# Threshold search by ratios for eight rounds, then by added steps from a table

## The chip, the cores and the metric

The kernel runs on one core of a Trainium2 chip. The metric is the device time of one execution in microseconds (us). Three runs of the kernel before gave 2688.05 us in the median, from 2686.79 to 2696.35.

## The reference

Four graph layers run one after the other on x (2048 rows of 512) with an adjacency matrix of 2048 x 2048. The change touches only the first layer. Cut to what matters there:

```python
for s in range(2):
    logits = (Xa @ W1) @ W2 @ (Xa @ W3).T              # 2048 x 2048
    # per row: softmax, sort, keep the largest entries until their sum reaches 0.9,
    # softmax over what is kept, zero elsewhere
    A  = keep_until_0_9(logits)
    Xf = R @ Xf                                        # R from the adjacency matrix
    Xa = A @ Xa
    Z  = Z + Xf @ U1[s] + Xa @ U2[s]
y = layernorm(X + Z) * gamma + beta
```

The kernel does not sort. For a row it searches by bisection for the threshold t at which the sum of all entries not below t is 0.9 of the row's total.

## The kernel before

`graph_phase` computes the first layer. The 2048 rows lie in 16 tiles of 128 rows (one row per partition) and 2048 columns; a step s of 0 or 1 is one turn of the loop above, so there are 32 searches, each of `BISECT_STEPS` = 21 rounds. One round reads the whole tile of exponentials and compares a sum with a goal.

The work of each engine is a list written out by hand (`ORDER`), and each engine goes through its own list in order; semaphores tie the lists together. In the lists `scores` is the product that makes a tile's logits (TensorE), `max` its row maximum (VectorE), `exp` the exponentials (ScalarE), `mask` the pass that sets entries below the threshold to zero (VectorE), `tr` a transpose of the masked tile (TensorE), `pt` the copy of it out of PSUM (ScalarE), `mm` the product with Xa (TensorE), `xa` its copy out of PSUM with the row scale (ScalarE), and `rel` the product with the adjacency matrix. `kq`, `uy`, `ue` are the small products behind `xa`.

The 16 searches of a step are shared out:

- VectorE takes the tiles 1 to 4, 6 to 9 and 11 to 13 in batches (`BATCHES`), with the next trial values prepared by GpSimd (`hl`, L600 and L601), and tile 15 alone. A round of VectorE is `rnd`: a pass per tile (L659), a comparison (L661), and the choice of the next trial (L665 for a batch, L672 with L655 for the single tile).
- ScalarE takes the tiles 0, 5, 10 and 14 ("lanes"), one after the other, in both steps, and in step 1 also the first 8 rounds of tile 15. A round of ScalarE is `S` (a pass with Sign, L791) and `R`: a pass with Relu (L795) and then five instructions on one number per partition, L796, L797, L798, L799 and L802 (L804 in the last round). Between the rounds stand the copies and scalings that TensorE waits for (L712 and L717), the exponentials (L780) and the diagonals (L878).

The trial value moves by a factor in each round: L799 makes the factor out of the sign of the comparison and two table columns (`spread`, `middle`), L802 multiplies. Every small instruction is chained: `Chain` lets it raise a semaphore that the next one waits for. In step 0 tile 15 is the last tile; its mask and scaling (L682, L688) come ahead of its `tr`, and behind that the `scores` of step 1 begin. In step 1 tile 15 is the last again, and the next phase (`project_phase`) follows it.

## Time and profile before

| what | value |
|---|---|
| median of three runs | 2688.05 us |
| the profiled execution | 2683.22 us |
| span of its trace, first to last instruction | 2681.4 us |
| TensorE matmul, busy | 2493.2 us (93%) |
| VectorE, busy | 2146.4 us (80%) |
| ScalarE, busy | 1564.2 us (58%) |
| GpSimd, busy | 415.7 us (16%) |

The first layer takes the span up to about 1565 us, and the busy shares over the whole span hide that: up to there all three of TensorE, VectorE and ScalarE are over nine tenths busy in most slices, behind it ScalarE has little to do. Times below are counted from the start of the span. Line numbers are those of the kernel before.

### The profile page before, as it was taken

The page shows a single profiled execution, that of the slowest core. Times are in us where ns is not written, and L with a number is a line of the kernel's source. Part 1 is how long each engine was busy: PE and PEld are TensorE (multiplying, and loading weights), DVE is VectorE, ACT ScalarE, POOL GpSimd, SP SyncE. Part 2 cuts the span into 40 slices and gives each one's busy share as a digit, 9 for nine tenths or more (in the row PEclk, how much of TensorE's full clock was granted, in tenths as well). Part 3 has the DMA queues.
Part 4 walks back from the last instruction along what each step waited for, and adds up shares of the span by engine and source line. Part 5 has one row for each costly group of instructions (what it writes and reads, how often), then busy time and mean ns, then how long its engine had stood idle before and what let it go on. Part 6 is the DMA issues. An engine that isn't in the chain of part 4 may idle for free. (4 is left out here: it accounts for less than half of the span.)

```text
span 2681.4 us, 23242 instructions
## 1 busy us (share of the span) xinstructions
PE 2493.2 (93%) x7936; PEld 1099.1 (41%) x7936; DVE 2146.4 (80%) x2433; ACT 1564.2 (58%) x2523; POOL 415.7 (16%) x276
## 2 busy tenths in 40 slices
PE   5899988989886999999999989999999998999999
PEld 2344444444442444444444444444444443222224
DVE  5899999999987999999999966355555556899883
ACT  6999999999429999997998321122222224021202
POOL 0222022245202212231355100000000000000000
PEclk8899999999997999999999999999999998999999
DMA  6413211101100342222221130322222321001202
GB/s 247 159 38 126 63 31 38 49 32 30 38 10 30 95 136 81 74 76 92 76 91 52 32 133 32 106 94 95 93 96 87 102 79 62 32 17 49 88 11 85
DMA packets 140845, 198.06 MB, mean 74 GB/s; under 512 B 14440, under 2 KB 88104, under 8 KB 135344
## 3 DMA queue, kind: packets, MB, share of 16 engines
q1 hardware_dynamic: 140720, 196.50, 22.7%
q8 instruction: 66, 1.08, 0.2%
q14 instruction: 59, 0.48, 0.1%
HBM read 149.76 MB, written 46.17 MB: 73 GB/s over the span
## 5 line engine op out<-in xcount | busy, mean ns | idle before, releaser
L659 DVE SCALAR_TENSOR_TENSOR g_junk<-g_prob,g_next_trial 128x2048 uint8<-128x2048 f32 x462 | 1094.3, 2369 | 15.5
L795 ACT ACTIVATE g_junk_act<-g_prob,g_neg_trial 128x2048 uint8<-128x2048 f32 x176 | 352.0, 2000 | 3.4
L791 ACT ACTIVATE g_junk_act<-g_prob,g_neg_trial 128x2048 uint8<-128x2048 f32 x176 | 352.1, 2001 | 2.1
L600 POOL TENSOR_SCALAR g_met_trial<-g_next_trial 128x4 f32<-128x4 f32 (+1 forms) x126 | 157.3, 1249 | 996.3 <-DVE g_next_trial L665 737.9
L1039 PE MATMUL g_psum<-g_B,g_late_room 128*128 128x512 f32 x512 | 233.5, 602 | 15.3 <-ACT g_late_room L712 10.4
L2164 PE MATMUL e_acc<-e_prob,Wh 128*64 128x512 f32 x1024 | 231.0, 601 | 12.7 <-DVE e_prob L2133 12.7
L2133 DVE SCALAR_TENSOR_TENSOR e_prob<-e_source,reach,edge 128x2048 f32<-128x2048 f32 (+1 forms) x128 | 225.0, 1811 | 20.7 <-PE e_acc L2164 11.1
L601 POOL TENSOR_SCALAR g_next_trial<-g_next_trial 128x4 f32<-128x4 f32 (+1 forms) x126 | 228.4, 1813 | 9.0
L991 PE MATMUL g_psum<-room,g_adj_T 128*128 128x512 f32 x512 | 222.9, 592 | 7.4 <-DMA g_adj_T<-in_adj_t_dram 7.4
L1499 PE MATMUL t_psO<-V,t_PT 128*128 128x512 f32 x512 | 228.0, 593 | 0.8 <-ACT t_PT L1390 0.8
L1480 PE MATMUL t_psL<-hT,Wh 128*128 128x512 f32 x512 | 222.5, 592 | 3.8 <-DVE room L1344 2.4
L1039 PE MATMUL g_psum<-room,g_late_room 128*128 128x512 f32 x480 | 219.7, 604 | 4.4 <-ACT g_late_room L717 4.3
L991 PE MATMUL g_psum<-g_B,g_adj_T 128*128 128x512 f32 x512 | 222.6, 592 | 0.2 <-DMA g_adj_T<-in_adj_t_dram 0.2
L991 PEld LDWEIGHTS g_psum<-room,g_adj_T 128*128 128x128 f32 x512 | 97.1, 190 | 130.5 <-issue 121.5
L1480 PEld LDWEIGHTS t_psL<-hT,Wh 128*128 128x128 f32 x512 | 97.0, 190 | 126.0 <-issue 122.7
L991 PEld LDWEIGHTS g_psum<-g_B,g_adj_T 128*128 128x128 f32 x512 | 97.2, 190 | 123.0 <-issue 122.0
L1039 PEld LDWEIGHTS g_psum<-g_B,g_late_room 128*128 128x128 f32 x512 | 95.2, 192 | 127.1 <-issue 107.2
L2164 PEld LDWEIGHTS e_acc<-e_prob,Wh 128*64 128x64 f32 x1024 | 70.6, 138 | 172.2 <-issue 158.1
L1323 DVE TENSOR_TENSOR t_x_rows<-t_x_rows,t_o_row 128x512 f32<-128x512 f32 x16 | 11.1, 692 | 161.6 <-ACT t_o_row L1427 161.6
L1499 PEld LDWEIGHTS t_psO<-V,t_PT 128*128 128x128 f32 x512 | 93.5, 190 | 101.0 <-issue 99.5
L1039 PEld LDWEIGHTS g_psum<-room,g_late_room 128*128 128x128 f32 x480 | 89.4, 194 | 108.6 <-issue 101.3
L1390 ACT COPY t_PT<-t_psT 128x512 f32<-128x512 f32 x64 | 37.3, 587 | 164.7 <-PE t_psT L1452 164.7
(241 smaller groups left out, 3264.2 us busy)
## 6 DMA issues: line engine op xcount, KB each, us to landing
g_adj_T<-in_adj_t_dram SPq DMA_DIRECT2D x256, 128.0 KB, 2.4
room<-in_adj_dram SPq DMA_DIRECT2D x16, 1024.0 KB, 8.1
room<-in_adj_t_dram SPq DMA_DIRECT2D x16, 1024.0 KB, 6.0
g_late_room<-in_adj_dram SPq DMA_DIRECT2D x12, 1024.0 KB, 5.3
y<-g_late_room SPq DMA_DIRECT2D x32, 256.0 KB, 2.6
g_row_in<-y SPq DMA_DIRECT2D x32, 256.0 KB, 2.9
x<-t_x_rows SPq DMA_DIRECT2D x32, 256.0 KB, 2.5
e_source<-src SPq DMA_DIRECT2D x6, 1024.0 KB, 6.3
```

The source lines that it names most:

```text
L600: nc.gpsimd.tensor_scalar(met_trial[:, k % 2, 0:w], next_trial[:, k % 2, 0:w], hi, None, ALU.mult).then_inc(choices_set, 1)
L601: nc.gpsimd.tensor_scalar(next_trial[:, (k + 1) % 2, 0:w], next_trial[:, k % 2, 0:w], lo, None, ALU.mult)\
L659: chain(nc.vector.scalar_tensor_tensor(out=junk[:, :], in0=row, scalar=at[:, m:m + 1], in1=row, op0=ALU.is_ge, op1=ALU.mult, accum_out=mas ...
L791: chain(nc.scalar.activation(junk_act[:, :], row, ACT.Sign, bias=neg_trial[:, :], accum_out=balance[:, :]))
L795: chain(nc.scalar.activation(junk_act[:, :], row, ACT.Relu, bias=neg_trial[:, :], accum_out=excess[:, :]))
L991: mm = nc.tensor.matmul(bank, adj_T[:, m % RING, jj, :], rows[:, j, :], start=False, stop=(j == NT - 1))
L1039: mm = nc.tensor.matmul(bank, turned, rows[:, j, :], start=(j == 0), stop=(j == NT - 1))
L1390: nc.scalar.copy(out, psT[turn % 2][0:out.shape[0], :]).then_inc(t_emptied, 1)
L1480: mm = nc.tensor.matmul(psL[:, c * 512:(c + 1) * 512], qT[:, k, i * P:(i + 1) * P], hT[:, k, c * 512:(c + 1) * 512], start=(k == 0), stop= ...
L1499: mm = nc.tensor.matmul(psO[:, :], PT[:, (j * CH + c) % 4, n * P:(n + 1) * P], V[:, m, :], start=(m == 0), stop=(m == NT - 1))
L2133: nc.vector.scalar_tensor_tensor(out=tile_of(q, j, e), in0=source_of(p, e)[:, lo:hi], scalar=reach[:, j, h:h + 1], in1=edge[:, j, lo:hi], ...
L2164: mm = nc.tensor.matmul(acc[use % RING][e * HID:(e + 1) * HID, :], head_rows(2 * p + e, j), tile_of(q, j, e)[:, c * C:(c + 1) * C], start= ...
```

## The change

From round 8 on, ScalarE's lanes and the single tile of VectorE don't multiply the trial value by a factor any more but add or subtract a step. The steps are those of a table (`step_size`, 14 columns, filled once), scaled at round 8 by the trial value of that moment (`lane_step`, `row_step`).

- ScalarE, rounds 8 to 19 of a lane: L799 and L802 give way to one instruction that adds sign times step to the trial value. Round 8 gets one more instruction, the scaling of the table's 14 columns. Round 20 keeps two: one shifts the trial, one writes the result. The first eight rounds are as before; so is all of step 1's tile 15 on ScalarE, which has only eight.
- VectorE, tile 15, rounds 8 to 20: the comparison, the choice (L672) and the multiplication (L655) give way to a comparison with a subtraction of 0.5 and one multiply-and-add. Round 8 scales the table too, round 20 has one more multiply-and-add. In step 0 these are 13 of 21 rounds, in step 1 all 13 that VectorE runs.
- The batches, GpSimd's work and all lists of `ORDER` are unchanged. The columns of `spread` and `middle` become 8 each, so 42 fills at the start become 16 and 14.

```diff
--- before.py
+++ after.py
@@ -16,6 +16,7 @@
 EPS = 1e-5
 TOP_P = 0.9
 BISECT_STEPS = 21
+FINE_FROM = 8
 
 
 class Chain:
@@ -294,6 +295,11 @@
     WIDTH = -math.log((1 - TOP_P) / N * 0.99) + 1e-3
     LEAST = (1 - TOP_P) / N * 0.99
     up = [math.exp(WIDTH / 2 ** (k + 1)) for k in range(BISECT_STEPS)]
+    FINE = BISECT_STEPS - FINE_FROM
+    FINE_WIDTH = math.exp(WIDTH / 2 ** FINE_FROM) - 1
+    raised = up[:FINE_FROM] + [1 + FINE_WIDTH / 2]
+    quarter = [FINE_WIDTH / 2 ** (n + 2) / raised[FINE_FROM] for n in range(FINE)]
+    step_values = quarter[:-1] + [-quarter[-1], quarter[-1] + 2.1e-6]
     y1_dram, y2_dram, b0_dram, c_dram, e_dram, q_dram, k_dram = dram
 
     with ExitStack() as scope:
@@ -324,7 +330,9 @@
         met = sb("met", [P, T], I32)
         (neg_trial, goal_2, excess, balance, above_2, lack, reached, factor, n_column) = (
             sb(n, [P, 1]) for n in ("neg_trial", "goal_2", "excess", "balance", "above_2", "lack", "reached", "factor", "n_column"))
-        spread, middle = sb("spread", [P, BISECT_STEPS]), sb("middle", [P, BISECT_STEPS])
+        spread, middle = sb("spread", [P, FINE_FROM]), sb("middle", [P, FINE_FROM])
+        step_size, lane_step, row_step = (sb(n, [P, FINE + 1]) for n in ("step_size", "lane_step", "row_step"))
+        side = sb("side", [P, 1])
         lane_floor = sb("lane_floor", [P, STEPS * NT])
         psum = scope.enter_context(nc.psum_tensor("g_psum", [P, 2 * N], F32))
 
@@ -420,8 +428,8 @@
             slot = 6 + (n - EARLY) // 4
             return prob[:, slot, (n % 4) * 512:(n % 4 + 1) * 512].rearrange("p (k n) -> p k n", k=KT)
 
-        def change(k, sign=1.0):
-            hi = sign * (up[k + 1] if k + 1 < BISECT_STEPS else 1.0 - 2e-6)
+        def change(k):
+            hi = up[k + 1] if k + 1 < BISECT_STEPS else 1.0 - 2e-6
             return hi, hi / up[k]
 
         block = scope.enter_context(nc.Block())
@@ -610,11 +618,12 @@
         @block.vector
         def _(dve):
             chain = Chain(dve, chain_s)
-            for k in range(BISECT_STEPS):
-                last = k + 1 == BISECT_STEPS
-                hi, lo = change(k, -1.0 if last else 1.0)
+            for k in range(FINE_FROM):
+                hi, lo = raised[k + 1], raised[k + 1] / raised[k]
                 nc.vector.memset(spread[:, k:k + 1], (hi - lo) / 2)
                 nc.vector.memset(middle[:, k:k + 1], (hi + lo) / 2)
+            for n, value in enumerate(step_values):
+                nc.vector.memset(step_size[:, n:n + 1], value)
             nc.vector.memset(n_column[:, :], float(N)).then_inc(columns_set, 1)
             for g in range(G):
                 if g:
@@ -647,17 +656,30 @@
                             dve.wait_ge(trial_set, choices + 1)
                         elif begun:
                             dve.wait_ge(floor_set, lane_turn[s, tiles[0]] + 1)
-                            chain(nc.vector.tensor_scalar(floor[:, 0:w], lane_floor[:, first:first + w], -(1 - 5e-7) / up[begun], None,
+                            chain(nc.vector.tensor_scalar(floor[:, 0:w], lane_floor[:, first:first + w], -(1 - 5e-7) / raised[begun], None,
                                                           ALU.mult))
                         else:
                             chain(nc.vector.tensor_scalar(floor[:, 0:w], total[:, first:first + w], LEAST, None, ALU.mult))
-                    if not paired:
-                        chain(nc.vector.tensor_scalar(trial[:, 0:w], floor[:, 0:w], up[k], None, ALU.mult))
+                    if not paired and k <= FINE_FROM:
+                        chain(nc.vector.tensor_scalar(trial[:, 0:w], floor[:, 0:w], raised[k], None, ALU.mult))
+                    if not paired and k == FINE_FROM:
+                        chain(nc.vector.tensor_scalar(row_step[:, :], step_size[:, :], trial[:, 0:1], 2.0, ALU.mult, ALU.mult))
                     at = next_trial[:, k % 2, 0:w] if paired else trial[:, 0:w]
                     for m, tile in enumerate(tiles):
                         row = prob[:, slot_of[s, tile], :]
                         chain(nc.vector.scalar_tensor_tensor(out=junk[:, :], in0=row, scalar=at[:, m:m + 1], in1=row,
                                                              op0=ALU.is_ge, op1=ALU.mult, accum_out=mass[:, m:m + 1]))
+                    if not paired and k >= FINE_FROM:
+                        last = k + 1 == BISECT_STEPS
+                        step = row_step[:, k - FINE_FROM:k - FINE_FROM + 1]
+                        chain(nc.vector.tensor_scalar(side[:, :], mass[:, 0:1], goal[:, 0:1], 0.5, ALU.is_lt if last else ALU.is_ge,
+                                                      ALU.subtract))
+                        if last:
+                            chain(nc.vector.scalar_tensor_tensor(out=trial[:, 0:1], in0=row_step[:, FINE:FINE + 1], scalar=-0.5,
+                                                                 in1=trial[:, 0:1], op0=ALU.mult, op1=ALU.add))
+                        chain(nc.vector.scalar_tensor_tensor(out=floor[:, 0:1] if last else trial[:, 0:1], in0=side[:, :], scalar=step,
+                                                             in1=trial[:, 0:1], op0=ALU.mult, op1=ALU.add))
+                        continue
                     chain(nc.vector.tensor_tensor(met[:, 0:w], mass[:, 0:w], goal[:, 0:w], ALU.is_ge))
                     if paired:
                         choices += 1
@@ -796,6 +818,18 @@
                     chain(nc.scalar.activation(above_2[:, :], balance[:, :], ACT.Identity, bias=n_column[:, :]))
                     chain(nc.scalar.activation(lack[:, :], above_2[:, :], ACT.Identity, scale=neg_trial[:, :], bias=goal_2[:, :]))
                     chain(nc.scalar.activation(reached[:, :], lack[:, :], ACT.Sign, scale=-0.5, bias=excess[:, :]))
+                    if k == FINE_FROM:
+                        chain(nc.scalar.activation(lane_step[:, :], step_size[:, :], ACT.Copy, scale=neg_trial[:, :]))
+                    step = lane_step[:, k - FINE_FROM:k - FINE_FROM + 1] if k >= FINE_FROM else None
+                    if k + 1 == BISECT_STEPS:
+                        chain(nc.scalar.activation(factor[:, :], neg_trial[:, :], ACT.Identity, scale=-1.0,
+                                                   bias=lane_step[:, FINE:FINE + 1]))
+                        nc.scalar.activation(lane_floor[:, n:n + 1], reached[:, :], ACT.Identity, scale=step, bias=factor[:, :])\
+                            .then_inc(floor_set, 1)
+                        continue
+                    if k >= FINE_FROM:
+                        chain(nc.scalar.activation(neg_trial[:, :], reached[:, :], ACT.Identity, scale=step, bias=neg_trial[:, :]))
+                        continue
                     chain(nc.scalar.activation(factor[:, :], reached[:, :], ACT.Identity, scale=spread[:, k:k + 1],
                                                bias=middle[:, k:k + 1]))
                     if k + 1 < lane_rounds[s, i]:
```

## Rows read from the trace of the kernel before

**Rows 1.** Busy time by stretch; columns start:end, length, engines, granted clock, DMA

```profile
80.00:663.40 583.40, 547.28 (x1481) 253.59 (x1482) 569.59 (x590) 559.13 (x889) 170.70 (x114) 0.97 0.19 61
840.00:1500.00 660.00, 629.06 (x1647) 285.43 (x1647) 638.31 (x659) 594.45 (x945) 214.10 (x137) 0.99 0.27 83
```

**Rows 2.** Timeline of ScalarE, end of a lane round; start, duration, engine, line

```profile
1086.39 0.39 ACT L799 ACTIVATE g_factor<-g_reached,g_middle,g_spread 128x1 f32<-128x1 f32 x1
1086.81 0.29 ACT L802 ACTIVATE g_neg_trial<-g_neg_trial,g_factor 128x1 f32<-128x1 f32 x1
1087.14 1.07 ACT L717 COPY g_late_room<-g_psum 128x512 f32<-128x512 f32 x2
```

**Rows 3.** Instructions of L799 alone by stretch (one per lane round); columns as Rows 1

```profile
1020.00:1112.00 92.00, 5.03 (x13) 1.00 0.27 80
1165.00:1220.00 55.00, 3.09 (x8) 1.00 0.18 53
1333.00:1392.70 59.70, 3.48 (x9) 1.00 0.20 58
```

**Rows 4.** Timeline of VectorE, end of a round of tile 15, step 0

```profile
759.31 0.16 DVE L661 TENSOR_TENSOR g_met<-g_mass,g_goal 128x1 int32<-128x1 f32 x1
759.50 0.22 DVE L672 COPY_PREDICATED_SCALAR g_floor<-g_met,g_trial 128x1 f32 x1
759.75 0.15 DVE L655 TENSOR_SCALAR g_trial<-g_floor 128x1 f32<-128x1 f32 x1
759.94 2.35 DVE L659 SCALAR_TENSOR_TENSOR g_junk<-g_prob,g_trial 128x2048 uint8<-128x2048 f32 x1
```

**Rows 5.** Groups of VectorE: scalar a constant (L66), a column (L688); count, busy, mean ns

```profile
L66 DVE TENSOR_SCALAR room<-room 128x2048 f32<-128x2048 f32 x6 | 7.4, 1227 | 0.2
...
L688 DVE TENSOR_SCALAR g_prob<-g_prob,g_inv_kept 128x2048 f32<-128x2048 f32 x1 | 1.3, 1287 | 0.0
```

**Rows 6.** Timeline of VectorE, wait for the scores of tile 15, step 0

```profile
668.54 2.29 DVE L630 TENSOR_REDUCE g_neg_max<-g_psum 128x1 f32<-128x2048 f32 x1 [5.17 <-PE g_psum L960]
```

**Rows 7.** Waits of TensorE, 245 to 663 us: total, times, longest

```profile
PE g_psum L911 <- ACT g_late_room L712: 18.1, 6, 4.6
```

**Rows 8.** Timeline of TensorE, step 0: first transposes of tile 14 and tile 15

```profile
703.50 1.09 PE L911 MATMUL g_psum<-ident,g_prob 128*128 128x128 f32 x8 [2.36 <-DVE g_prob L682]
...
793.98 1.97 PE L911 MATMUL g_psum<-ident,g_prob 128*128 128x128 f32 x8 [9.24 <-DVE g_prob L688]
```

**Rows 9.** Waits of TensorE, 1012 to 1272 us

```profile
PE g_psum L981 <- ACT g_late_room L712: 4.8, 3, 2.4
PE g_psum L991 <- DMA g_adj_T<-in_adj_t_dram: 3.9, 1, 3.9
PE g_psum L1039 <- ACT g_late_room L712: 1.7, 1, 1.7
PE g_psum L1039 <- ACT g_late_room L717: 1.1, 1, 1.1
```

**Rows 10.** Timeline of ScalarE, two places where it waits for TensorE

```profile
1012.85 0.69 ACT L712 ACTIVATE g_c_row<-g_psum,g_inv_degree 128x512 f32<-128x512 f32 x1 [3.28 <-PE g_psum L991]
...
1272.40 0.69 ACT L712 ACTIVATE g_late_room<-g_psum,g_inv_kept 128x512 f32<-128x512 f32 x1 [8.43 <-PE g_psum L1039]
1272.99 0.58 ACT L717 COPY g_late_room<-g_psum 128x512 f32<-128x512 f32 x1
```

**Rows 11.** Waits of TensorE, 1272 to 1444 us

```profile
PE g_psum L1039 <- ACT g_late_room L712: 8.7, 4, 3.2
```

**Rows 12.** Timeline of TensorE, eight matmuls without and with a wait ahead

```profile
1353.71 3.70 PE L1039 MATMUL g_psum<-g_B,g_late_room 128*128 128x512 f32 x8
...
1393.53 5.37 PE L1039 MATMUL g_psum<-g_B,g_late_room 128*128 128x512 f32 x8 [2.41 <-ACT g_late_room L712]
```

**Rows 13.** Timeline of VectorE: last mask of step 1

```profile
1534.90 2.35 DVE L682 SCALAR_TENSOR_TENSOR g_prob<-g_prob,g_floor 128x2048 f32<-128x2048 f32 x1
```

**Rows 14.** Timeline of TensorE: first transposes behind the last mask

```profile
1546.10 1.04 PE L911 MATMUL g_psum<-ident,g_prob 128*128 128x128 f32 x8
```

## The prediction

> **What bounds the kernel now.** The page's chain of waits reaches back only to 2252 us, long behind the stage that changes, so I read that stage by stretches and by waits. First the windows: between 80 and 663 us VectorE is busy 569.6 of 583.4 us, ScalarE 559.1, TensorE 547.3; between 840 and 1500 us 638.3, 594.5 and 629.1 of 660 [rows 1]. All three are near their limit, and their lists are fixed, so the question is which of them waits for which. Second, the waits. VectorE hardly waits: one wait of 5.17 us for the scores of tile 15 in step 0 [rows 6], some for scores at the start of step 1, and little later. TensorE waits for ScalarE in many small pieces, the largest group before 663 us being 18.1 us in six waits [rows 7], then 4.8 + 1.7 + 1.1 us between 1012 and 1272 us [rows 9] and 8.7 us between 1272 and 1444 us [rows 11]. Third, who is last where the two steps end. In step 0 TensorE stands 9.24 us before the first transpose of tile 15, for VectorE [rows 8]: VectorE sets the end of step 0. In step 1 the last mask is done at 1534.90 + 2.35 = 1537.25 us [rows 13] and TensorE turns that tile only from 1546.10 us [rows 14]: TensorE is 8.85 us behind VectorE and sets the end of step 1, and what makes it late are its waits for ScalarE. So VectorE's time counts in step 0 and ScalarE's counts in step 1, through TensorE.
>
> **The change part by part.**
>
> ScalarE, price of a round. Today L799 starts at 1086.39, L802 at 1086.81 and the next instruction at 1087.14 us [rows 2]. L802 goes: 0.33 us. The one that stays takes its scale and its bias from columns, as L799 does (0.39 us), so it costs what L799 costs. Rounds 8 to 19 are twelve, 12 x 0.33 = 4.0 us; the scaling of the 14-column table in round 8 costs one instruction of L802's form again, 0.33 us (13 more columns are at most some hundredths); round 20 keeps two instructions with the same operands in the other order, nothing. So 3.6 us per lane, 29 us for eight lanes. Almost none of it is on the path by itself; it counts where TensorE waits for ScalarE.
>
> By the Trainium skill (page "ScalarE: Activation LUTs", section "What ACT_TABLE_LOAD costs") an instruction with constants takes 186 ns plus 0.833 ns per element, each column operand adds about 93 ns, and neighbours overlap by about 93 ns; by that, estimated, the dropped one is worth 0.19 us and not 0.33. The trace speaks against the overlap for these: L802 starts 0.03 us after L799 has ended [rows 2].
>
> VectorE, price of a round of tile 15. L661 starts at 759.31 us behind one pass, the next pass at 759.94 us; between them lie L661, L672 and L655: 0.63 us [rows 4]. After the change two instructions lie there. No row shows a small one of these two forms. Their operands from columns cost: the 2048-element form takes 1287 ns with one column and 1227 with a constant [rows 5], so 0.06 us. With the 0.15 and 0.16 us of the small forms and the 0.04 us between two [rows 4], each new one takes 0.25 us from start to start, two 0.50. From 0.15 us (no surcharge, pitch 0.19) to 0.30 (pitch 0.34) are my bounds. Over rounds 8 to 20 today: 13 x 0.63 = 8.2 us. After: round 8 keeps L655 (0.19) and scales the table (0.25), two more 0.50; rounds 9 to 19 eleven times 0.50; round 20 three times 0.25; together 7.2. It saves 1.0 to 1.1 us, with the bounds from -1.5 (slower) to +2.7. I take 1.1. In step 0 all of it is on the path, since TensorE stands waiting for that tile [rows 8]. In step 1 it adds to the 8.85 us by which VectorE is early and is worth nothing. The fills at the start become 12 fewer; they lie ahead of the arrival of x, nothing.
>
> ScalarE's saving in step 0. VectorE's batches do not change, so up to 663 us VectorE stays where it is, whatever ScalarE does. Then it waits 5.17 us for the scores of tile 15 [rows 6]. They stand in TensorE's list behind work in which it waited for ScalarE [rows 7]. By then three lanes have saved 3 x 3.6 = 10.9 us. Part is lost, as ScalarE then stands ready before TensorE has finished; I let the whole first lane go, as it ends before the first long wait of TensorE. The other two bring 7.2 us, more than 5.17. So this wait goes, and VectorE is 5.2 us early from there. What is late next is VectorE itself: the 2.36 us that TensorE stands ahead of tile 14's transposes for a mask [rows 8] stay or grow, and the rest of TensorE's list up to 784 us keeps its 9.24 us of room. Step 0 brings 5.2 + 1.1 = 6.3 us.
>
> ScalarE's saving in step 1. (a) Lane of tile 0, up to 1012 us: ScalarE waits there 3.28 us itself for TensorE [rows 10], so most of the lane's 3.6 us becomes a longer wait; TensorE gets perhaps 0.3. (b) 1012 to 1272 us: the lane of tile 5 has all its 13 late rounds by 1112 us, and that of tile 10 has 8 by 1220 us [rows 3]: 3.6 + 7 x 0.33 = 5.9 us. TensorE's waits for ScalarE there are 4.8 + 1.7 + 1.1 = 7.6 us, the last at 1220 us [rows 9], so it can take nearly all: 5.6. What the lane saves after 1220 us is lost, for ScalarE waits 8.43 us for TensorE at 1272.40 [rows 10]. The 3.9 us for a transfer [rows 9] stay: its issue is in line behind ScalarE's copy and moves with it. (c) 1272 to 1444 us: of the 8.7 us of waits [rows 11] the first, 3.16 us, falls at 1323, before the lane of tile 14 reaches round 8. Nine rounds lie between 1333 and 1392.7 us [rows 3], 8 x 0.33 = 2.6 us, which meets the wait of 2.41 us at 1393.53 [rows 12]. Some is lost where ScalarE's copies already follow the transposes at once; I take 1.4, and 0 to 1.0 more from the last three rounds. Behind that wait eight matmuls take 5.37 us where 3.70 is usual [rows 12]: with a shorter wait these 1.7 us of low clock may go as well. So (c) is 1.4 to 4.1; I take 2.0. Sum of step 1: 0.3 + 5.6 + 2.0 = 7.9 us. It stays inside the room of 8.85 us that VectorE leaves [rows 13, 14], which grows by what VectorE saves.
>
> The next phase starts when TensorE, ScalarE and the last copy are through, and moves as a whole; nothing behind it changes.
>
> **Sum.** 5.2 + 1.1 + 7.9 = 14.2 us. The profiled execution of 2683.22 us becomes 2669.0. It is 4.8 us below the median of the three runs, 2688.05, so the median goes to 2673.8 us.
>
> **The rivals.**
>
> (A) ScalarE's time is absorbed in larger part. For it speaks that the two engines follow each other closely, so that each place at which ScalarE is already just in time cuts the lead; against it, that the waits of TensorE recur (7.6 and 8.7 us). If half of each of the three gains arrives (2.6, 1.1 of VectorE, 4.0) it is 7.7 us, 2680.4. The same time comes, 8 to 10 us, if small ScalarE instructions already overlap, as two unlike neighbours do by 0.10 us at 1272.99 us [rows 10], so that a dropped one is worth 0.2 us: that is what the skill's rule above would do here.
>
> (B) The gain is larger, 17 to 22 us, about 2669: the waits that shrink take more stretches of low clock with them, as at 1393 us (1.7 us each [rows 12]).
>
> (C) Slower: the granted clock in step 0. When TensorE is early and VectorE is not as much, TensorE stands longer ahead of tile 14's transposes than 2.36 us [rows 8]. If its clock then stayed low for the 80 us of work up to tile 15, it would need up to twice the time; the first 9.24 us of this are hidden [rows 8], and the gain of 14.2 is used up once the low clock costs over 23 us there. If it costs 30, the time is 2695. The trace speaks against it: after 2.41 us of waiting one group of eight is slow, not a whole stretch [rows 12].
>
> (D) The change doesn't do what it says. No instruction depends on the data (21 rounds always run), so other thresholds would change no time. Only the count of instructions could: if the compiler kept L802's like, (A) or less.
>
> **How the numbers follow.** Forecast 0.57 (2669 to 2679), A 0.25, B 0.13, C 0.04, D 0.01. The range is from 2667, inside B, to 2683, the low end of A's gains. Half a per cent is 13.4 us, about what a measurement of this kernel tells from no change; the bound is 2674.6 us. The forecast lies 0.8 us beyond it, so of its 0.57 I give 0.33 to faster and 0.24 to same; B is faster, A and D same, C slower: 0.46, 0.50, 0.04. As such it is nearly even.
>
> **What would show each step.** The group L802 falls from 167 to 71 instructions of its form and each new lane round is 0.33 us shorter from L799's place to the next instruction. Tile 15's rounds go from 3.03 to about 2.90 us. VectorE's wait ahead of the row maximum near 668 us is gone. TensorE's wait ahead of tile 15's transposes in step 0 is 8 us, and step 1's last mask ends 2 to 9 us ahead of its transposes. The waits of TensorE for L712 after 1012 us fall by about 7 us. I am wrong if TensorE's waits near 1065, 1220 and 1393 us stay as they are (A), if the low clock after 700 us gets longer (C), or if the new VectorE instructions take over 0.3 us.

## The result and the profile after

The changed kernel takes 2683.07 us (median of 9 runs, 2677.40 to 2685.96). The kernel before, run beside it, takes 2691.62 us (9 runs, 2685.73 to 2696.35), so it was 3.6 us slower there than in its first three runs. The ratio is 0.9969, interval 0.9957 to 0.9982: 8.3 us faster (5 to 12), within half a per cent. The forecast was a gain of 14.2 us and a time of 2673.8, 9.3 us too low: 3.6 us of it is the level of before, the other 5.7 us is the size of the gain (8.6 us between the two medians, 8.3 by the ratio). The time lies just outside the range, which ended at 2683.

The profiled execution of after took 2682.89 us (span 2681.0), that of before 2683.22 (span 2681.4). One pair of executions would show no gain at all. TensorE was busy 2493.2 us before and 2503.3 after with the same 7936 matmuls, and stood idle 188.2 us before and 177.7 after: 10.5 us of waiting are gone and 10.1 us of slower running have come. How much of the second belongs to the change is the main question of the experiments.

The sizes of the edited rounds first. Groups of ScalarE by form, up to 1600 us (count, busy us, mean ns, idle ahead):

```profile
L831 ACT ACTIVATE g_neg_trial<-g_reached,g_neg_trial,g_lane_step 128x1 f32<-128x1 f32 x96 | 37.1, 387 | 3.2
L836 ACT ACTIVATE g_neg_trial<-g_neg_trial,g_factor 128x1 f32<-128x1 f32 x71 | 20.9, 295 | 2.3
...
L822 ACT ACTIVATE g_lane_step<-g_step_size,g_neg_trial 128x14 f32<-128x14 f32 x8 | 2.5, 307 | 0.3
```

Timeline of ScalarE in after, end of a late lane round (answers to [rows 2]):

```profile
1082.32 0.29 ACT L820 ACTIVATE g_reached<-g_lack,g_excess 128x1 f32<-128x1 f32 x1
1082.65 0.39 ACT L831 ACTIVATE g_neg_trial<-g_reached,g_neg_trial,g_lane_step 128x1 f32<-128x1 f32 x1
1083.07 0.59 ACT L739 COPY g_late_room<-g_psum 128x512 f32<-128x512 f32 x1
```

Timeline of VectorE in after, a late round of tile 15 in step 0 (answers to [rows 4]):

```profile
755.54 0.21 DVE L675 TENSOR_SCALAR g_side<-g_mass,g_goal 128x1 f32<-128x1 f32 x1
755.79 0.22 DVE L680 SCALAR_TENSOR_TENSOR g_trial<-g_side,g_row_step,g_trial 128x1 f32<-128x1 f32 x1
756.05 2.35 DVE L670 SCALAR_TENSOR_TENSOR g_junk<-g_prob,g_trial 128x2048 uint8<-128x2048 f32 x1
```

The 71 instructions of the two-instruction form (before 167) are the early rounds, and 96 are the twelve late rounds of eight lanes. A late round ends 0.42 us after L831's start, where before it was 0.75 us [rows 2]: 0.33 us. Tile 15's two small instructions take 0.51 us where three took 0.63 [rows 4]. Both prices came as forecast.

Busy time of the two stretches in after (answers to [rows 1], same columns), and the waits of TensorE in 245 to 663 us (the largest row alone), in 1012 to 1268 and in 1268 to 1440 us (all rows):

```profile
80.00:663.40 583.40, 551.77 (x1503) 255.72 (x1504) 568.09 (x587) 556.11 (x862) 187.54 (x114) 0.97 0.19 61
840.00:1500.00 660.00, 634.22 (x1655) 288.53 (x1654) 637.86 (x658) 578.26 (x895) 224.09 (x136) 0.98 0.27 83
```

```profile
PE g_psum L945 <- ACT g_late_room L734: 14.3, 6, 3.9
...
PE g_psum L1025 <- DMA g_adj_T<-in_adj_t_dram: 4.3, 1, 4.3
PE g_psum L1073 <- ACT g_late_room L734: 1.3, 1, 1.3
PE g_psum L1015 <- ACT g_late_room L734: 0.9, 1, 0.9
PE g_psum L1073 <- ACT g_late_room L739: 0.8, 1, 0.8
...
PE g_psum L1073 <- ACT g_late_room L734: 7.6, 4, 3.2
PE g_psum L1025 <- DMA g_adj_T<-in_adj_t_dram: 0.7, 1, 0.7
PE g_psum L1073 <- ACT g_late_room L739: 0.7, 2, 0.5
PE g_psum L1015 <- ACT g_late_room L734: 0.3, 1, 0.3
```

TensorE's waits for ScalarE between 1012 and 1272 us fell from 7.6 [rows 9] to 3.0. Behind that, the one row of before fell from 8.7 [rows 11] to 7.6, but three rows came in that before did not have: 0.7, 0.7 and 0.3 us, of which 0.5 us stands in before too, just behind its window. So TensorE's waits there are as long as they were. And in 840 to 1500 us TensorE is busy 5.2 us longer than before, and VectorE, the busiest of the three in [rows 1], is as busy as it was. The timeline of TensorE in after shows where the time went:

```profile
38.36 5.37 PE L966 MATMUL g_psum<-g_prob,g_w 128*128 128x512 f32 x8 [2.53 <-ACT g_prob L768]
45.00 3.70 PE L994 MATMUL g_psum<-g_KK,g_q_tile 64*128 64x512 f32 x16 [1.27 <-ACT g_KK L777]
...
699.70 1.97 PE L945 MATMUL g_psum<-ident,g_prob 128*128 128x128 f32 x8 [8.06 <-DVE g_prob L704]
789.17 1.97 PE L945 MATMUL g_psum<-ident,g_prob 128*128 128x128 f32 x8 [7.75 <-DVE g_prob L710]
1002.72 8.43 PE L1025 MATMUL g_psum<-room,g_adj_T 128*128 128x512 f32 x12 [3.09 <-DMA g_adj_T<-in_adj_t_dram]
1230.54 5.40 PE L1025 MATMUL g_psum<-room,g_adj_T 128*128 128x512 f32 x8 [4.25 <-DMA g_adj_T<-in_adj_t_dram]
1388.60 3.67 PE L1073 MATMUL g_psum<-g_B,g_late_room 128*128 128x512 f32 x8 [1.49 <-ACT g_late_room L734]
...
1453.14 4.25 PE L1039 MATMUL g_psum<-g_w,g_U 128*128 128x1 f32 x32
...
1564.72 3.31 PE L1234 MATMUL p_psT<-ident,room 128*128 128x128 f32 x16 [4.76 <-PEq L305]
```

and the same places in before, as far as the rows ahead of the prediction don't have them:

```profile
38.04 3.67 PE L932 MATMUL g_psum<-g_prob,g_w 128*128 128x512 f32 x8 [1.84 <-ACT g_prob L746]
42.99 3.70 PE L960 MATMUL g_psum<-g_KK,g_q_tile 64*128 64x512 f32 x16 [1.27 <-ACT g_KK L755]
...
1007.31 5.42 PE L991 MATMUL g_psum<-room,g_adj_T 128*128 128x512 f32 x12 [3.47 <-DMA g_adj_T<-in_adj_t_dram]
1236.41 3.70 PE L991 MATMUL g_psum<-room,g_adj_T 128*128 128x512 f32 x8 [3.90 <-DMA g_adj_T<-in_adj_t_dram]
...
1458.81 3.63 PE L1005 MATMUL g_psum<-g_w,g_U 128*128 128x1 f32 x32
...
1568.75 3.55 PE L1200 MATMUL p_psT<-ident,room 128*128 128x128 f32 x16 [4.76 <-PEq L299]
```

Four marks cut the kernel: the first scores (42.99 before, 45.00 after), the first transposes of tile 15 in step 0 (793.98 [rows 8], 789.17), the start of the next phase (1568.75, 1564.72), and the span's end. Between them lie step 0 (751.0, then 744.2 us) and step 1 (774.8, then 775.5). Step 0 gained 6.8 us (6.3 forecast); counted from the start of the span, tile 15's transposes come only 4.8 us earlier, as the first scores are 2.0 us late. Step 1 gained nothing in this pair. The same work takes longer where TensorE's clock is low: eight matmuls of this form take 3.70 us at a granted clock of 1.00 and took 5.37 at 0.68 at 1393 us before [rows 12]. Those take 3.67 now, as hoped; but those at 38 us, 1002 us, 1230 us and 1453 us (three groups one behind the other, of which the first is shown) take 1.7, 3.0, 1.7 and 1.6 us longer.

A second profile of the kernel before (before_again, below) tells which of these places can be the change's. There the eight matmuls of 1393 us run in 3.67 us behind the same wait, with no edit:

```profile
1397.55 3.67 PE L1039 MATMUL g_psum<-g_B,g_late_room 128*128 128x512 f32 x8 [2.43 <-ACT g_late_room L712]
```

Those of 1230 us take 6.37 us in it, and the three groups of 1453 us as long as in after (11.7 us, where before's first profile has 10.0). So the differences at 1230, 1393 and 1453 us lie between executions of one kernel. Those at 38 and 1002 us are left; they are taken up below.

### The profile page after: what moved, and what is told of

It is laid out like the page before. It is cut to its first block and busy times, and to the rows that moved or that the text cites. A ratio compares the mean times of both kernels' runs of the same rounds, so it can differ in the third digit from the quotient of the medians.

```text
span 2681.0 us, 23122 instructions
## 1 busy us (share of the span) xinstructions
PE 2503.3 (93%) x7936; PEld 1104.0 (41%) x7936; DVE 2144.4 (80%) x2401; ACT 1539.1 (57%) x2435; POOL 445.0 (17%) x276
## 5 line engine op out<-in xcount | busy, mean ns | idle before, releaser
L608 POOL TENSOR_SCALAR g_met_trial<-g_next_trial 128x4 f32<-128x4 f32 (+1 forms) x126 | 170.5, 1353 | 977.5 <-DVE g_next_trial L687 716.7
L609 POOL TENSOR_SCALAR g_next_trial<-g_next_trial 128x4 f32<-128x4 f32 (+1 forms) x126 | 236.8, 1879 | 9.0
L739 ACT COPY g_late_room<-g_psum 128x512 f32<-128x512 f32 x132 | 74.6, 587 | 100.1 <-PE g_psum L945 98.1
## 6 DMA issues: line engine op xcount, KB each, us to landing
y<-g_late_room SPq DMA_DIRECT2D x32, 256.0 KB, 2.5
g_row_in<-y SPq DMA_DIRECT2D x32, 256.0 KB, 2.9
x<-t_x_rows SPq DMA_DIRECT2D x32, 256.0 KB, 2.3
```

The lines of the kernel that those rows point to most:

```text
L608: nc.gpsimd.tensor_scalar(met_trial[:, k % 2, 0:w], next_trial[:, k % 2, 0:w], hi, None, ALU.mult).then_inc(choices_set, 1)
L609: nc.gpsimd.tensor_scalar(next_trial[:, (k + 1) % 2, 0:w], next_trial[:, k % 2, 0:w], lo, None, ALU.mult)\
```

## The experiments

The ratios below are to the kernel before, run beside each in the same batch. "Step 0", "step 1" and "rest" are the differences between the four marks of one profiled execution.

### Each part alone

A pair of flags says in which steps of the graph the lanes (FINE_ACT) and the single tile (FINE_DVE) use added steps:

```diff
+FINE_ACT, FINE_DVE = (0, 1), ()
...
-                    if k >= FINE_FROM:
+                    if k >= FINE_FROM and s in FINE_ACT:
```

act_only has ((0, 1), ()), dve_only ((), (0, 1)), act_s0 ((0,), ()), act_s1 ((1,), ()).

> Only ScalarE's lanes take the steps, in both graph steps; tile 15 on VectorE keeps its three small instructions. By the sum of the prediction: 5.2 + 7.9 = 13.1 us faster than before. If the saving of step 1 is absorbed by ScalarE's own waits for TensorE: 6 to 8 us. If the waits do shrink as forecast but TensorE runs longer at its low clock: also 6 to 9 us, and in the trace TensorE's busy time lies above the 2493.2 us of before by 5 us or more while its idle time is shorter by 10 or more.

> Only tile 15 on VectorE takes the steps; ScalarE's lanes keep factor and multiplication. By the sum: 1.1 us faster, which five rounds hardly tell from no change; the rounds of tile 15 go from 3.03 to 2.90 us. If VectorE's part had been mis-sized, it would differ from no change by 3 us or more.

> Only the four lanes of step 0 take the steps. By the sum: 5.2 us faster, VectorE's wait of 5.17 us for the scores of tile 15 gone. If TensorE's gain is absorbed already in step 0: 0 to 2 us, and the wait stays.

> Only the four lanes of step 1 take the steps. By the sum: 7.9 us faster, TensorE's waits for ScalarE between 1012 and 1272 us down from 7.6 to about 2 us. If absorbed: 0 to 3 us, and these waits stay above 5 us. If eaten by low clock: 0 to 4 us with the waits down to 2 us all the same.

| kernel | median us | ratio, interval | step 0 | step 1 | rest |
|---|---|---|---|---|---|
| before, first profile | 2691.24 (33 runs) | 1 | 751.0 | 774.8 | 1112.7 |
| act_only | 2684.03 | 0.9972 (0.9962 to 0.9982) | 745.6 | 777.9 | 1115.8 |
| dve_only | 2689.86 | 0.9994 (0.9985 to 1.0003) | 751.7 | 778.4 | 1116.4 |
| act_s0 | 2683.97 | 0.9983 (0.9974 to 0.9992) | 744.6 | 780.0 | 1113.3 |
| act_s1 | 2687.55 | 0.9992 (0.9983 to 1.0001) | 751.5 | 774.6 | 1113.1 |

By the ratios ScalarE's part in step 0 is worth 4.6 us, in step 1 2.2, VectorE's part 1.6; together 8.4, which is what the whole change brought (each is uncertain by some 2.5 us, so the last two could be nothing). ScalarE's parts together, act_only, bring 7.5 us: the 6 to 9 of its two rivals and not 13.1. The forecast had 5.2, 7.9 and 1.1 for the parts. So the term of step 1 is the one that fell, and the others are consistent with what was measured. The profile says the same without the spread of the times: with ScalarE's edit in step 0 alone, step 0 is 6.4 us shorter. Of VectorE's part the profile shows that TensorE waits 8.21 us for tile 15 in dve_only where it waited 9.24 [rows 8], 1.03 us less (1.1 forecast). The length of step 0 is too coarse to show it (751.7 us, and 751.0 and 752.3 in before's two profiles).

```profile
795.48 1.97 PE L952 MATMUL g_psum<-ident,g_prob 128*128 128x128 f32 x8 [8.21 <-DVE g_prob L715]
```

### The profiles once more

> The kernel before once more. Its first profile (2683.22 us) lies below all nine of its other times. If that was a lucky execution: TensorE busy 2500 us here, not 2493, with idle time the same 188 us within 1; tiles 9 and 10 at 52.9 to 54.7 and 25.8 at tile 10 as in both earlier profiles of this timing.

> The changed kernel once more, for one profile: is the low clock that its first profile shows in step 1 (55.2 us at tiles 9 and 10, 27.5 us from the transposes of tile 10 to those of tile 14) a property of the kernel or of one execution? If of the kernel: 55 to 56.5 and 27.4 to 27.5 again, TensorE busy 2500 to 2505. If of the execution: one of them at 53 or 25.8.

| profile | first scores | step 0 | step 1 | rest | TensorE busy, idle |
|---|---|---|---|---|---|
| before | 42.99 | 751.0 | 774.8 | 1112.7 | 2493.2, 188.2 |
| before_again | 43.47 | 752.3 | 778.1 | 1112.6 | 2498.2, 188.3 |
| after | 45.00 | 744.2 | 775.5 | 1116.3 | 2503.3, 177.7 |
| after_again | 44.93 | 744.6 | 775.2 | 1115.7 | 2498.8, 181.7 |

The first profile of before was a lucky execution: before_again has the same sum of waits, but 5 us more of TensorE's time, and step 1 is 3.3 us longer. Over both pairs the first scores come 1.7 us later, step 0 is 7.2 us shorter, step 1 1.1 us, and the rest 3.4 us longer. With the four profiles of the parts, step 1 takes 777.8 us in the mean of the four without ScalarE's edit in it (774.8 to 780.0) and 775.8 in the four with it (774.6 to 777.9): 2.0 us, uncertain by some 3, and 2.2 by act_s1's ratio.

Where in step 1 these 2 us arise can be told by cutting it at two of VectorE's row maxima, the one that starts at 1014.93 us in before's first profile and the one at 1268.80 (their rows are shown further down). Means of the same four and four profiles, with their spread:

| stretch of step 1 | without ScalarE's edit in it | with it | gain | forecast |
|---|---|---|---|---|
| up to the maximum at 1014.93 | 221.6 (220.9 to 222.9) | 223.1 (221.9 to 224.0) | -1.5 | 0.3 |
| from there to the one at 1268.80 | 255.4 (253.9 to 256.0) | 252.0 (251.4 to 252.6) | 3.4 | 5.6 |
| from there to the next phase | 300.8 (300.0 to 301.2) | 300.7 (300.1 to 302.0) | 0.1 | 2.0 |

The longer rest need not be the change's doing, as kernels without it have it too: of the 14 profiles taken in all, five have a rest of 1112.6 to 1113.3 us, and these are before, before_again, act_s0, act_s1 and after_late (below); nine have 1115.4 to 1116.4, dve_only, before_wqk and before_late among them. Where the difference arises can be seen in the stretch ahead of the last phase. Windows of before_again and of after between the same two instructions (columns as in [rows 1]):

```profile
2240.80:2266.40 25.60, 13.73 (x29) 5.11 (x29) 12.77 (x18) 14.97 (x42) 0.40 (x1) 0.68 0.30 102
```

```profile
2231.40:2259.60 28.20, 16.41 (x28) 5.97 (x28) 12.51 (x18) 12.58 (x33) 0.40 (x1) 0.61 0.26 93
```

The same work, no longer wait, a granted clock of 0.61 in place of 0.68: 2.6 us. The forecast's sum of waits had no term for this, and a single profile of each kernel can't price a change of 8 us.

The 1.7 us at the start are less clear. Eight matmuls at 38 us run in 5.37 us (granted clock 0.67) and not 3.67. All eight profiles of kernels with neither edit or only one of them have their first scores at 42.7 to 43.8 us; of the six with both edits, five have them at 44.9 to 45.4 and one, after_late, at 43.3. The shorter list of fills is not the reason: act_only has the same fills as after (8, 8 and 14 columns) and its first scores at 43.53 us. The cause stays open.

### A shorter round still

```diff
-                    chain(nc.scalar.activation(above_2[:, :], balance[:, :], ACT.Identity, bias=n_column[:, :]))
-                    chain(nc.scalar.activation(lack[:, :], above_2[:, :], ACT.Identity, scale=neg_trial[:, :], bias=goal_2[:, :]))
+                    if k < FINE_FROM:
+                        chain(nc.scalar.activation(above_2[:, :], balance[:, :], ACT.Identity, bias=n_column[:, :]))
+                    above = above_2 if k < FINE_FROM else balance
+                    chain(nc.scalar.activation(lack[:, :], above[:, :], ACT.Identity, scale=neg_trial[:, :], bias=goal_2[:, :]))
```

> The changed kernel with, in ScalarE's 13 late rounds of each tile, the operation above_2 = balance + n left out too and balance read in its place. The thresholds are then wrong, and the output is not the reference's: it measures the time of a still shorter round only. It takes a further 13 x 0.33 = 4.3 us off each lane, after the 3.6 us of the change. Theory (step 0 is now bound by VectorE's passes, step 1 pays only where TensorE waits for ScalarE, 3.0 us left in the stretch of tiles 1 to 10 and 7.6 at tiles 11 to 15, of which 1 by ScalarE): step 0 the same within 0.7 us, step 1 shorter by 1 to 3 us, time 1 to 4 us below the changed kernel. Rival (every us off a lane is worth what the forecast said, 7.9 us in step 1 for 3.6): 8 us or more below the changed kernel. Rival (all absorbed by TensorE's own products): within 0.7 us of the changed kernel.

The thresholds are wrong in this kernel; it asks only for the time. 2675.96 us, ratio 0.9948 (0.9930 to 0.9966), 5.6 us below the changed kernel by the two ratios, whose intervals overlap. Step 0 is 743.2 us in its profile, 1.0 to 1.4 less than after's two (0.7 expected), so VectorE was indeed the bound there: TensorE now waits 11.48 us for it ahead of tile 14's transposes. Step 1 is 769.5 us, 5.9 less. That is more than the theory's 1 to 3 and less than the rival's 8. Of it 5.2 us lie between VectorE's row maximum at 974 us and the one at 1265 us (1259 in dose), where VectorE's own waits fell from 6.8 and 5.7 us in after's two profiles to 0.9. For some 2 us of that, TensorE's work from 835 to 969 us was done in 131.1 us where after's two took 133.7 and 133.5, with 0.7 us less of waiting and the rest at a higher granted clock (0.97, then 0.95).

```profile
699.05 1.97 PE L947 MATMUL g_psum<-ident,g_prob 128*128 128x128 f32 x8 [11.48 <-DVE g_prob L704]
```

### Without the waits for transfers

In step 1 TensorE waits twice for a tile of adj_T, at 1002 and 1230 us. The second wait follows the two 1 MB loads of w_qk, which stand just ahead of that tile on SyncE's written list. before_wqk and after_wqk move them:

```diff
-... oout:1.3 wqk:1.0 adj:1.9.6 ...
+... oout:1.3 adj:1.9.6 ...
-... inf:1.12 ino:1.6 ...
+... inf:1.12 wqk:1.0 ino:1.6 ...
```

> The kernel before, with the two 1 MB weight loads of w_qk moved on SyncE's written list from ahead of adj:1.9.6 to behind inf:1.12 (some 84 us later). In before they are issued at about 1225 us and the products of tile 9 of step 1 wait 3.9 us for adj_T at about 1230 us [rows 9], and the stretch of products behind that wait runs at a low granted clock. Theory (step 1 lost its gain to the low clock behind DMA waits that the lanes do not set): the wait of 3.9 us falls under 1 us, and the stretch behind it (52.9 to 54.7 us in before and in the VectorE-only variant) falls to about 51; time 3 to 6 us below before. Rival (absorbed: TensorE catches up with ScalarE's lane anyway): the wait for DMA turns into a longer wait for ScalarE at the next tile, time within 1.5 us of before.

> The same move on the changed kernel. Theory: with the DMA wait gone the lanes' shorter rounds show in step 1: time 4 to 7 us below the changed kernel (about 2677), and 10 us or more below before_wqk. Rival (absorbed): 0 to 2 us below the changed kernel, and 8 us or less below before_wqk, since step 1's other margins take the rest.

before_wqk: 2683.70 us, ratio 0.9976 (0.9967 to 0.9984), 6.5 us below before; step 1 is 771.9 us, and the wait of 3.9 us at 1230 us is gone. So moving one item of a list brings nearly what the whole change does (6.5 and 8.3 us). after_wqk: 2679.43 us, ratio 0.9964 (0.9950 to 0.9977), only 3.2 us below before_wqk and 1.3 below the changed kernel, and step 1 is 773.5 us, 1.6 us longer than before_wqk's. These are the rival's numbers. TensorE is earlier now and finds other waits. Timeline of TensorE in after_wqk:

```profile
1306.21 5.40 PE L1074 MATMUL g_psum<-g_B,g_late_room 128*128 128x512 f32 x8 [2.52 <-ACT g_late_room L740]
...
1398.89 6.89 PE L1026 MATMUL g_psum<-room,g_adj_T 128*128 128x512 f32 x12 [2.93 <-DMA g_adj_T<-in_adj_t_dram]
```

The first was 0.26 us in before_wqk and comes from ScalarE's softmax of tile 14, which waits 2.27 us for VectorE's maximum. The second isn't in before_wqk at all; that transfer is issued behind two other 1 MB loads (first:1.0, L586 and L588), and TensorE meets it only when it is early: before has no such wait, after has one of 0.7 us. Both have a low clock behind them (5.40 for 3.70, 6.89 for 5.42).

after_wqk_ein also cures the wait at 1002 us:

```diff
-... ein:1.7 ein:1.8 ... ein:1.15 q:1.9 adj:1.0.5 adj:1.0.6 ...
+... ein:1.7 q:1.9 adj:1.0.5 ein:1.8 ... ein:1.11 adj:1.0.6 ein:1.12 ... ein:1.15 ...
```

> As after_wqk, and the loads ein:1.8 to ein:1.15 on SyncE's list also go behind adj:1.0.5 and adj:1.0.6, so that the adj_T load that TensorE waits for at about 1003 us (3.1 us in the changed kernel, 3.5 in before, with products at a low granted clock behind it) is issued earlier. Theory: that wait falls under 1 us and the 12 products behind it take 5.4 us, not 8.4; a further 2 to 5 us, time about 2674. Rival (the waits of step 1's start are set by the row work on VectorE and ScalarE anyway): the wait moves to tiles 0 and 1's transposes, time as after_wqk within 1 us. A loss is possible if the moved ein tiles come late for the row work: then a new wait of VectorE or GpSimd for a DMA of L-ein shows between 1010 and 1060 us.

2676.63 us, ratio 0.9950 (0.9937 to 0.9963); step 1 is 765.6 us. The wait at 1002 us fell to 0.9 us. A further 3.8 us, in the range of the theory, though the two intervals overlap. Its profile flatters it: 5.6 of the 7.9 us by which step 1 is shorter than after_wqk's lie behind 1268 us, where three groups behind waits ran at the full clock that did not in after_wqk (the one of 5.40 us above in 3.70, behind a wait of 2.56).

In before_late and after_late the w_qk loads go behind oout:1.8, where no tile of adj_T is left to load, with the ein loads as above:

```diff
-... inf:1.12 wqk:1.0 ino:1.6 ...
+... inf:1.12 ino:1.6 ...
-... head:1.0 oout:1.8 ino:1.14 ...
+... head:1.0 oout:1.8 wqk:1.0 ino:1.14 ...
```

> The kernel before with both DMA waits of step 1 meant to go: the w_qk loads on SyncE's list behind oout:1.8 (about 1434 us, where no adj_T tile is left to load), and ein:1.8 to ein:1.15 behind adj:1.0.5 and adj:1.0.6. Theory: no DMA wait at 1003, 1230 or 1310 us; the stretch of tiles 9 and 10 takes 49 us, not 53 to 55; time 7 to 11 us below before. Rival (the early ein loads were needed): a gain of 4 to 6 us only.

> The same list on the changed kernel; with before_late it asks what the change is worth where TensorE waits for no DMA in step 1. Forecast's own terms, if the DMA waits and the low clock behind them had been what took the gain: 14.2 us below before_late (6.3 in step 0, 7.9 in step 1). Rival (step 1's waits for ScalarE were worth less than the forecast's term even without DMA waits, since in the nine comparisons so far they shrank by 5 us in all, and the waits for VectorE and the 8.7 us at tiles 11 to 15 hardly move): 9 to 12 us below before_late, with step 1's share 3 to 5. In either case 5 to 9 us below the changed kernel, near 2674 or below.

| kernel | median us | ratio, interval | step 0 | step 1 | rest |
|---|---|---|---|---|---|
| before_late | 2687.78 | 0.9988 (0.9978 to 0.9998) | 751.6 | 772.0 | 1115.7 |
| after_late | 2672.59 | 0.9945 (0.9931 to 0.9958) | 745.3 | 768.6 | 1112.8 |

By the ratios the change is worth 0.43%, 11.6 us (7 to 16), on this list, where it was 8.3 on the old one. In the profiles step 0 gives 6.3 us (to a tenth what the forecast had) and step 1 3.4: the rival's numbers, not the 7.9 of the forecast. Cut at the same two maxima, the 3.4 are 0.0, 1.9 and 1.6 us. What holds the middle of step 1 now can be seen. Waits of VectorE from 1012 to 1268 us in before_late (the whole answer), and none at all in after_late:

```profile
DVE g_neg_max L629 <- PE g_psum L959: 2.4, 1, 2.4
```

Timeline of ScalarE, softmax of tile 14 in step 1, in before_late and in after_late:

```profile
1268.79 0.71 ACT L711 ACTIVATE g_c_row<-g_psum,g_inv_degree 128x512 f32<-128x512 f32 x1
1269.63 1.97 ACT L779 ACTIVATE g_prob<-g_psum,g_neg_max 128x2048 f32<-128x2048 f32 x1
```

```profile
1257.32 0.71 ACT L733 ACTIVATE g_c_row<-g_psum,g_inv_degree 128x512 f32<-128x512 f32 x1
1261.63 1.97 ACT L801 ACTIVATE g_prob<-g_psum,g_neg_max 128x2048 f32<-128x2048 f32 x1 [3.60 <-DVE g_neg_max L638]
```

ScalarE stands 3.60 us for VectorE's row maximum, and VectorE has not waited once in 256 us. VectorE has become the bound of the middle of step 1. before_late itself gained less than expected (3.2 us against 7 to 11) though its step 1 matches before_wqk's: its time is uncertain by 2.7 us, and its rest is of the longer kind.

after_late is also the fastest of all these kernels: 14.8 us below before, about 6.5 us below the changed kernel.

## Why the prediction was right and wrong

**Price of a lane round, 0.33 us: right.** The rule of the Trainium skill (page "ScalarE: Activation LUTs", section "What ACT_TABLE_LOAD costs"), by which neighbours overlap and a dropped one is worth an estimated 0.19 us, does not hold for these chained one-element instructions: the round is shorter by 0.33 us.

**Price of tile 15's round: right.** 0.51 us in place of 0.63 (0.50 forecast); TensorE's wait for that tile in step 0 is 1.03 us shorter (1.1 forecast).

**Step 0, 6.3 us: right.** 6.2 to 7.7 us in the pairs of profiles. VectorE's wait for the scores of tile 15 [rows 6] is gone in after (1.08 us of it is left in after_late), and the time reappears where the forecast looked for it: TensorE stands 8.06 us ahead of tile 14's transposes (2.36 before [rows 8]). Rival C is refuted: its clock did not stay low through the 90 us that follow, which took 89.5 us (90.5 before). The time in room ahead of tile 15 was 7.75 us (8 forecast).

**Step 1, 7.9 us: the step that failed.** It measured 2.0 us over eight profiles, 2.2 by act_s1's ratio, and 3.4 where the two transfers are out of the way. The waits that the forecast counted did shrink, by about 5 us of the 7 it had; what failed is the path, that time taken out of TensorE's waits for ScalarE is time taken out of step 1. Another sign shows it: the last mask was to end 2 to 9 us ahead of its transposes, and it ends 9.6 us ahead (at 1532.45 and 1542.07 us in after) where before had 8.85. TensorE gained nothing on VectorE; the two came forward together. All three terms were too large.

First, term (b), 5.6 us between 1012 and 1272 us; it measured 3.4. I priced what ScalarE can give and what TensorE can take, and looked for VectorE only at the end of step 1, where it is 8.85 us early [rows 13, 14]. VectorE's own waits in the middle I passed over as "little later". Rows of before and of after for VectorE's maxima:

```profile
1014.93 2.29 DVE L630 TENSOR_REDUCE g_neg_max<-g_psum 128x1 f32<-128x2048 f32 x1
1083.46 2.29 DVE L630 TENSOR_REDUCE g_neg_max<-g_psum 128x1 f32<-128x2048 f32 x1 [3.22 <-PE g_psum L960]
1168.93 2.29 DVE L630 TENSOR_REDUCE g_neg_max<-g_psum 128x1 f32<-128x2048 f32 x1
1268.80 2.29 DVE L630 TENSOR_REDUCE g_neg_max<-g_psum 128x1 f32<-128x2048 f32 x1 [1.42 <-PE g_psum L960]
```

```profile
1013.21 2.29 DVE L639 TENSOR_REDUCE g_neg_max<-g_psum 128x1 f32<-128x2048 f32 x1 [2.33 <-PE g_psum L994]
1080.36 2.29 DVE L639 TENSOR_REDUCE g_neg_max<-g_psum 128x1 f32<-128x2048 f32 x1 [1.79 <-PE g_psum L994]
1165.86 2.29 DVE L639 TENSOR_REDUCE g_neg_max<-g_psum 128x1 f32<-128x2048 f32 x1
1264.62 2.29 DVE L639 TENSOR_REDUCE g_neg_max<-g_psum 128x1 f32<-128x2048 f32 x1 [0.38 <-PE g_psum L994]
```

From the second of these maxima to the third it is 85.47 us before and 85.50 after. From the first to the last it is 253.87 and 251.41; less VectorE's waits in between, 4.64 and 2.17, it is 249.2 both times, and 249.1 to 249.8 in all 14 profiles. VectorE's passes fill this stretch but for its waits. So a shorter lane of ScalarE can bring at most these waits there: 4.6 us in the profile that the forecast was made from (6.4 to 6.6 in the other three without the edit), and 5.6 was out of its reach. The edit took 3.4 us of them and left 1.8 to 3.4; why it left these is not shown. By the Trainium skill (page "Perfetto Trace Analysis", section "Identifying the Most-Contended Engine") the engine with the highest occupancy is the one to work on first; in 840 to 1500 us that is VectorE, 638.3 of 660 us [rows 1]. The trace agrees in that VectorE's passes set the 249.2 us; ScalarE, the least busy of the three in that stretch, still had 3.4 us to give through VectorE's waits.

Second, term (a) and the transfers. The forecast had 0.3 us up to 1012 us; the stretch became 1.5 us longer. I let the 3.9 us at 1230 us "stay", and did not look at the wait at 1002 us. They are not fixed costs beside the sum. At 1002 us the wait is about the same, but the twelve matmuls behind it take 8.43 and 6.85 us in after's two profiles and 6.9 to 8.2 us in the three kernels with ScalarE's edit alone, where both profiles of before have 5.42 (granted clock 0.63 in after's first, 1.00 in before's first). VectorE then stands 2.33 us at 1013.21. In dose, with shorter rounds still, they take 5.42 again, so it is not the edit by itself. Where that wait is cut to 0.8 us, in the late pair, the stretch is as long with the edit as without. The wait at 1230 us grew from 3.90 and 3.71 us to 4.25 and 4.72: TensorE comes earlier, the transfer less so. Together some 2.7 us that after pays at these two places. How much of the lost gain that explains is not settled: by the ratios the change is worth 3.2 us where only the transfer of 1230 us is moved, 8.3 on the old list and 11.6 where both are moved, each uncertain by 3 to 5 us. The first of these numbers points the other way.

Third, term (c), 2.0 us, with 1.4 as its lower bound; it measured 0.1. The row that I summed shrank by 1.1 us, from 8.7 to 7.6, but other waits of TensorE came in its place. The 1.7 us of low clock at 1393 us [rows 12] were never tied to the wait: before_again does not have them. What remains, 3.15 and three times 1.5 us, did not change either when ScalarE's rounds became still shorter (7.6 us again in dose), so it does not hang on their length.

**Rivals.** A (absorbed, 7.7 us, "2680.4") has the right size, but by luck: its reason, half of each gain lost, is wrong, as step 0's gain arrived whole and step 1's by a quarter. B is refuted; low clock moved from one place to another instead of falling. D is refuted by the counts.

**The level.** The forecast took the median of three runs as the level, 2688.05. Nine runs gave 2691.62 and 33 gave 2691.24. I had noted that the profile lay 4.8 us below the median, but not drawn from it that both could be low.

## What to carry to other kernels

Where three engines are each over 85% busy, a time saved on one is worth at most the waits of each other engine that must keep up, counted in the same stretch: list all engines' own waits between two marks, not only how early each is at the end. Look at every wait for a transfer in the path of the gain: here moving one item on a queue was worth nearly as much (6.5 us) as the edit of the arithmetic (8.3), and the two gains did not add up until a second item was moved. And when a gain of 0.3% is to be explained, take two profiles of each kernel before comparing stretches; three of five differences between the first two lay between executions of one kernel.

## What was unexpected of the hardware

The same matmuls in the same order have a low clock at different places in different executions of one kernel, worth 3 us in step 1 of before (774.8 and 778.1 us). The rest, where all kernels do the same work, falls into two groups 3 us apart (1112.6 to 1113.3 and 1115.4 to 1116.4 us, nothing between). Shorter waits don't mean less of it: waits of TensorE fell by 6.6 to 10.5 us between the profiles, and its busy time for the same work rose by 0.6 to 5.1 us against before_again.

A pass of VectorE can take 0.9 us longer beside an addition on GpSimd (3.23 us, 2.35 elsewhere), and a small instruction 0.7 (0.85 us, where the same one takes 0.16 in step 0): in after, timelines of VectorE and of GpSimd (its spans are rough):

```profile
1357.08 3.23 DVE L670 SCALAR_TENSOR_TENSOR g_junk<-g_prob,g_next_trial 128x2048 uint8<-128x2048 f32 x1
...
1528.97 0.85 DVE L678 SCALAR_TENSOR_TENSOR g_trial<-g_row_step,g_trial 128x1 f32<-128x1 f32 x1
...
1355.94 2.23 POOL L616 TENSOR_TENSOR g_late_room<-g_late_room,g_row_in 128x512 f32<-128x512 f32 x1 [6.20 <-ACT g_late_room L734]
...
1526.97 2.83 POOL L616 TENSOR_TENSOR g_late_room<-g_late_room,g_row_in 128x512 f32<-128x512 f32 x1 [14.94 <-ACT g_late_room L734]
```

Four such additions fall between 1014 and 1265 us, each beside a pass of over 3.1 us. Since VectorE bounds the middle of step 1, they would be the next to look at; that was not tried.
